# Projecting the keys before the values at the start of a cross-attention and expert kernel

**Trace summary.** The page is one execution under the profiler, slowest core; times in us unless marked ns, Lnnn a source line. Parts: engine busy times, 40 slices in busy tenths (PEclk is TensorE's granted clock), DMA queues, the critical chain, the costliest instruction groups (busy, mean ns, idle before and its releaser), DMA issues.

```text
span 1270.8 us, 26954 instructions
## 1 busy us (share of the span) xinstructions
PE 1208.5 (95%) x9771; PEld 1179.7 (93%) x9772; DVE 637.2 (50%) x1268; ACT 455.1 (36%) x836; POOL 372.5 (29%) x490
## 2 busy tenths in 40 slices
PE   5789999998999999999999999999999999999995
PEld 2689999997999999999999999999999999999995
DVE  4567777775663333334533635454436335533442
ACT  0345555554342322223322424342234223322221
POOL 0273333333027720000232332232223322332232
PEclk9899999998999999999999999999999999999998
DMA  5422112212352211111322243241122411221121
GB/s 93 136 68 62 59 61 66 66 62 71 126 145 31 50 50 50 41 33 50 125 33 33 34 129 119 35 129 30 23 33 33 128 25 29 33 33 21 29 33 17
DMA packets 69965, 77.03 MB, mean 61 GB/s; under 512 B 27932, under 2 KB 66332, under 8 KB 68892
## 3 DMA queue, kind: packets, MB, share of 16 engines
q1 hardware_dynamic: 52532, 37.63, 11.0%
q0 software_dynamic: 16160, 19.22, 9.3%
q10 hardware_dynamic: 1240, 19.75, 4.0%
HBM read 53.61 MB, written 23.19 MB: 60 GB/s over the span
## 4 chain that ended last, share of the span: by engine, by line
PE 82%; DVE 5%; DMA 5%; issue 4%; POOL 2%; SPq 1%; ACT 0%; POOLq 0%; DVEq 0%; ACTq 0%
PE ps L658 45%; PE ps L644 23%; PE ps L523 5%; PE ps L532 4%; PE ps L630 2%; PE ps L513 2%; DVE smax L914 2%; DMA out_rows<-arena,rows_s 2%; PE ps L544 1%; DMA arena<-xn_d 1%; DVE stat L904 1%; DVE arena L921 1%; PE ps L499 1%; DMA mask_k<-in_mask_t 1%; DMA val_d<-raw 1%
## 5 line engine op out<-in xcount | busy, mean ns | idle before, releaser
L658 PE MATMUL ps<-xT_hi,w_hi 128*128 128x256 f32 x1664 | 472.3, 284 | 0.6 <-DVE arena L1001 0.6
L658 PE MATMUL ps<-xT_lo,w_hi 128*128 128x256 f32 x1664 | 472.0, 284 | 0.0
L658 PE MATMUL ps<-xT_hi,w_lo 128*128 128x256 f32 x1664 | 471.9, 284 | 0.0
L658 PEld LDWEIGHTS ps<-xT_hi,w_hi 128*128 128x128 f32 x1664 | 320.7, 193 | 0.8 <-DVE arena L1001 0.8
L658 PEld LDWEIGHTS ps<-xT_lo,w_hi 128*128 128x128 f32 x1664 | 320.7, 193 | 0.0
L658 PEld LDWEIGHTS ps<-xT_hi,w_lo 128*128 128x128 f32 x1664 | 320.7, 193 | 0.0
L768 ACT ACTIVATE arena<-ps 128x512 f32<-128x512 f32 x208 | 124.2, 597 | 544.3 <-PE ps L658 542.3
L1001 DVE TENSOR_TENSOR arena<-arena,ps 128x512 f32<-128x512 f32 x208 | 142.9, 688 | 333.9 <-PE ps L658 331.5
L462 POOL DMA_INDIRECT out_rows<-arena,rows_s x74 | 120.6, 1630 | 429.5 <-DVE rows_s L1024 385.2
L644 PE MATMUL ps<-w_hi,hid_hi 128*128 128x256 f32 x832 | 240.4, 289 | 0.2 <-issue 0.2
L644 PE MATMUL ps<-w_lo,hid_hi 128*128 128x256 f32 x832 | 236.1, 284 | 0.0
(11 more groups left out here) (133 smaller groups left out, 1315.1 us busy)
## 6 DMA issues: line engine op xcount, KB each, us to landing
raw<-in_experts ACTq DMA_DIRECT2D x6, 3072.0 KB, 10.7
arena<-in_x SPq DMA_DIRECT2D x64, 128.0 KB, 2.1
raw<-in_experts SPq DMA_DIRECT2D x2, 3072.0 KB, 10.9
x_d<-x SPq DMA_DIRECT2D x32, 128.0 KB, 2.0
xn_d<-xn SPq DMA_DIRECT2D x32, 128.0 KB, 1.7
arena<-xn_d SPq DMA_DIRECT2D x16, 256.0 KB, 2.9
arena<-x_d SPq DMA_DIRECT2D x16, 256.0 KB, 2.9
out_rows<-arena SPq DMA_DIRECT2D x16, 256.0 KB
```

Source lines behind the costliest of these rows:

```text
L658: i = mm(ps[:, bank, cut(f * BLK, BLK)], w[par][:, cut(o, P)], a[:, k, :], start=k == 0 and n == 0, stop=k == KT - 1 and n == 2)
```

**Timings so far.**

| what | value |
|---|---|
| time, median of 3 runs | 1277.79 us (1274.96 to 1278.83) |
| span of the profiled execution (no time of its own is given) | 1270.8 us |
| PE busy | 1208.5 us (95%) |
| DVE busy | 637.2 us (50%) |
| ACT busy | 455.1 us (36%) |
| POOL busy | 372.5 us (29%) |
| chain that ended last: PE / DVE / DMA | 82% / 5% / 5% |
| granted TensorE clock, mean | 0.985 of full speed |

**Task.**

```python
def _L0_xattn_ref(x, context, context_mask, Wq, Wk, Wv, Wo):
    q = (x @ Wq).reshape(B, N, HEADS, hd).transpose(0, 2, 1, 3)
    k = (context @ Wk).reshape(B, M, HEADS, hd).transpose(0, 2, 1, 3)
    v = (context @ Wv).reshape(B, M, HEADS, hd).transpose(0, 2, 1, 3)
    scores = jnp.einsum('bhid,bhjd->bhij', q, k) * scale
    scores = jnp.where(context_mask[:, None, None, :], scores, max_neg)
    attn = jax.nn.softmax(scores, axis=-1)
    out = jnp.einsum('bhij,bhjd->bhid', attn, v)
    return out.transpose(0, 2, 1, 3).reshape(B, N, DIM) @ Wo
...
x = x + _L0_xattn_ref(_layernorm(x), ctx_768, mask, Wq, Wk, Wv, Wo)
x = x + _L0_ffn_ref(_layernorm(x), shared and routed weights, router_w)   # SwiGLU, top 2 of 7
```

**Change tried.** On TensorE the four key products are issued ahead of the four value products, and VectorE's `key_values` works on the keys ahead of the values. The instructions themselves stay the same.

```diff
             pe.wait_ge(ld_ctx, 16 * CTX_LOADS)
+            for h in range(KT):
+                for k, kp in ((0, P), (1, DC - P)):
+                    last = mm(ps[:, h, 0:B * M], wkv_s[0:kp, 0, k, cut(h * P, P)], ctx_s[0:kp, k, :],
+                              start=k == 0, stop=k == 1)
+            last.then_inc(pe_keys, 1)
             for b in range(B):
                 for k, kp in ((0, P), (1, DC - P)):
                     last = mm(ps[0:M, 2 + b, 0:D], ctx_s[0:kp, k, cut(b * M, M)], wkv_s[0:kp, 1, k, :],
                               start=k == 0, stop=k == 1)
             last.then_inc(pe_vals, 1)
-            for h in range(KT):
...
-            last.then_inc(pe_keys, 1)
...
                 link(V.tensor_tensor(keep_v[0:M], keep_k[0:M], none[0:M], ALU.max))
-                dv.wait_ge(pe_vals, 1)
-                for b in range(B):
...
-                i.then_inc(dv_valx, 1)
                 dv.wait_ge(pe_keys, 1)
                 by_batch = [a.rearrange("p k (b m) -> p (k b) m", b=B) for a in (keys_m, drop, fill)]
...
                 for h in range(KT):
                     lay(V, 0, "keys", [h]).then_inc(dv_keys, 1)
+                dv.wait_ge(pe_vals, 1)
+                for b in range(B):
+                    by_head = val_x[0:M, b, :].rearrange("k (h c) -> k h c", h=H)
+                    V.tensor_scalar(by_head[:, :, 0:HD], ps[0:M, 2 + b, 0:D].rearrange("k (h c) -> k h c", h=H),
+                                    keep_v[0:M, b:b + 1], None, ALU.mult)
+                    i = V.tensor_copy(by_head[:, :, HD:], bc(keep_v[0:M, b:b + 1].to_broadcast([M, H]), 2, VW - HD))
+                i.then_inc(dv_valx, 1)
```

More of the change, by code:

```diff
@@ L501, in _ @@
             last.then_inc(pe_vals, 1)
-            for h in range(KT):
-                for k, kp in ((0, P), (1, DC - P)):
-                    last = mm(ps[:, h, 0:B * M], wkv_s[0:kp, 0, k, cut(h * P, P)], ctx_s[0:kp, k, :],
-                              start=k == 0, stop=k == 1)
-            last.then_inc(pe_keys, 1)
             pe.wait_ge(ld_const, 16 * CONST_LOADS)
```

**After the run.** The kernel needs nearly the same time, 0.45% more.

The changed kernel takes 1284.49 us (median of 16 runs, 1277.86 to 1285.34) against 1277.9 us (16 runs, 1271.71 to 1280.51) of the kernel before. The ratio is 1.0045, with a 95% interval of 1.0033 to 1.0057: 0.0045 x 1277.9 = 5.75 us slower (4.2 to 7.3 us).

What follows compares the result with a forecast made beforehand. The prediction took the values' way through VectorE, DRAM and layout to bound the start, with the first softmax behind it. Its sum was 1277.8 + 5.3 = 1283.1 us; it forecast 1283.0 us, range 1279 to 1286.5 us.

Steps and rivals of the forecast that it cites:

- the values are on the path and the keys are not: Before the first softmax: values pass VectorE, store, load and layout at 39.16 us; VectorE finishes the keys by 32.4 us.
- the keys' vector chain fits into the time in which TensorE makes the values: VectorE at the start: keys' chain from near 15.8 us, about 7.7 us long, over near 23.6 us, adding nothing.
- nothing downstream takes the 5.3 us up: After the values' layout: GpSimd's layouts move along, tiles follow at a fixed pace, TensorE fills the expert stage.
- the rise is 5.3 us: Whole kernel: values complete at 24.2 instead of 18.9 us; store, load and layout move by 5.3 us, and the time too.
- a possible gain for the other side: Stores or first low-clock tiles several us shorter, plus GpSimd overlap: within noise (0.25) or about 1275 us (faster: 0.03).

**Why the prediction was right.**

The main cause is shown: the change puts 5.36 us of key products ahead of the values' products, and the values' way through DRAM and back to VectorE is what the first softmax waits for. With the new order on TensorE alone, and VectorE's order as before, the kernel took 1285.47 us against 1279.66 us (ratio 1.0061, interval 1.0038 to 1.0084), which is as much as the rise of the whole change (1.0045, 1.0033 to 1.0057) within the intervals.

- That the values are on the path and the keys are not: right. The values' layout moved from 39.16 to 44.43 us, by 5.3 us. With the values handed over still later, by the keys' vector chain as well, the kernel took 15.6 us more than before; with the values late but the softmax taken out from behind them, it took as long as before (0.9995, interval 0.9981 to 1.001). That this last one comes out level is a coincidence, as moving the softmax also shortens the path.
- That the keys' vector chain fits into the time in which TensorE makes the values: right. It ended at 23.7 us, forecast near 23.6 us, and the values reached VectorE at 24.31 us, forecast 24.2 us. The margin of 0.6 us is small; with the new order on VectorE alone that chain came into the path at its full length (24.1 to 31.9 us).
- That nothing downstream takes the 5.3 us up: right as far as the traces go. GpSimd's first layout came 7.7 us later, and so did the first block of the expert stage. The rise measured over all runs, 5.75 us, is smaller than these 7.7 us; whether something after the first block gives part back, or the one profile of before was quick at its start already, is not shown.
- That the rise is 5.3 us: close, 5.75 us measured (4.2 to 7.3), and 1284.5 us against the 1283.0 us forecast. One term was left out of the sum. The clock was weighed as a possible gain for the other side; in the trace it is a loss. TensorE idles 14.5 us instead of 5.8 us ahead of its first work on tile 0's probabilities, its granted clock stays at the lower level (1.2 GHz) until about 60 us instead of 49 us, and 2.4 us are lost there. With twelve extra products that kept TensorE busy in the wait, the trace had those 2.4 us back at GpSimd's first layout; the median time did not show them (1285.35 us, four runs), so how much of the 5.75 us they are is open. That the sum without this term came within 0.5 us of the measured rise may therefore be luck in part.
- The 12.7 us between the two profiled spans are not the effect. 5.0 us of them come after the first block of the expert stage, where the profiled execution of before was quicker (933.8 us) than those of the changed kernel and of every variant (937.1 to 938.9 us).

**What to carry to other kernels.**

Where two independent products share one engine at the start, put first the one whose result has the longer way to go, here the one that travels through DRAM; here the 5.36 us of the other one, put ahead, moved the end of that way by 5.3 us. A wait that grows (here 6.78 to 16.11 us on VectorE) beside an operand that is ready early is a sign that the wrong one was hurried. And an engine that works in order can pay for a late operand in work that does not need it: moving the late layout behind the softmax brought the time back to that of the kernel before (1277.75 against 1279.66 us) without making the values earlier. Whether the kernel before would have gained from the same move was not run.

**What the runs showed of the hardware.**

A granted clock listed as 1.00, ahead of the first change of level that a trace lists, does not show that TensorE ran at the higher level. With the new order on TensorE alone the windows list 1.00 for 52 to 60 us:

```profile
52.00:60.00 8.00, 8.00 (x38) 1.00 0.57 225
```

Yet in that stretch the score products of line 532 start 0.26 us apart and the twenty products of probabilities and values (line 523) take 4.31 us, as in the changed kernel at a listed 0.50; at full rate the scores start 0.14 us apart. From TensorE's timeline of the run with the new order on TensorE alone:

```profile
53.34 0.46 PE L532 MATMUL ps<-w_lo,qT_hi 128*128 128x308 f32 x1
53.60 0.46 PE L532 MATMUL ps<-w_hi,qT_hi 128*128 128x308 f32 x1
...
54.37 4.31 PE L523 MATMUL ps<-vals,arena 128*128 128x34 f32 x20
...
64.69 0.30 PE L532 MATMUL ps<-w_lo,qT_hi 128*128 128x308 f32 x1
64.83 0.30 PE L532 MATMUL ps<-w_hi,qT_hi 128*128 128x308 f32 x1
```

The Trainium skill, on its page "TensorE: Matmul & The Clock Gate", section "Seeing it yourself", says that the clock's trace events "have been observed to be unreliable" on trn2 and that they are to be cross-checked; this trace agrees, as its listed 1.00 contradicts starts 0.26 us apart. Here the distances between the starts of equal products are the safer witness.

The values' way through DRAM is long for its size. In the window 20 to 46 us of the changed kernel the store and the load back move 0.68 MB in 10152 packets, all under 512 bytes:

```profile
DMA packets 10152, 0.68 MB, mean 26 GB/s; under 512 B 10152, under 2 KB 10152, under 8 KB 10152
```

From the first store's issue (26.31 us) to the load's landing (44.4 us) that is 18.1 us. The Trainium skill, page "DMA: Bandwidth & Descriptors", section "Specifications", names 512 bytes as the least transfer for the full line rate; the packets here are below it, and no run tried larger ones.
